# A query block in a free output bank in place of unread products

## The edit

Block 6 is made ahead of the loop, after block 5, in the second bank of O (columns 512 to 1023), where the twelve unread products stood. Step 0 makes block 7, step 1 makes none, and from step 2 on step g makes block g + 6, as before. The later handling of block 6 on ScalarE, VectorE and GpSimd moves from step 1 to step 0, that of block 7 from step 2 to step 1. values(0) waits for the low half of block 6 before it writes the second bank of O. Of weight quarter 2, groups 0 and 1 stay ahead of the loop, and groups 2 and 3 move behind the exponentials (ScalarE) and probabilities (VectorE) of step 0.

```diff
         def qbank(u):
+            if u == 6:
+                return O[:, 512:1024]
...
+        def query_at(g):
+            return 6 + g if g < 2 else g + 5 if 3 <= g < STEPS - 5 else None
...
-                if 6 <= u < 20:
+                if u == 6:
+                    pe.wait_ge(k_lo, 2)
+                    pe.wait_ge(v_lo, 2)
+                elif 6 < u < 20:
                     pe.wait_ge(q_lo, u - 1)
...
+                    if t == 2 and g == 0:
+                        pe.wait_ge(q_lo, 7)
...
             queries(5)
-            pe.wait_ge(q_lo, 4)
-            for i in range(12):
-                nc.tensor.matmul(S[:, 0:512], onesb[:, :], wq_w(0, i % DC, 0), start=True, stop=True)
+            queries(6)
...
-                if g + AHEAD < STEPS:
+                if g == 0:
+                    queries(7)
+                elif 2 <= g < STEPS - AHEAD:
                     queries(g + AHEAD)
...
-            for c in range(DC):
+            for c in range(2):
                 query_weight(2, c)
...
-                if g >= 1 and g + 5 < STEPS:
-                    query_squares(g + 5)
+                if g >= 1 and query_at(g) is not None:
+                    query_squares(query_at(g))
                 for half in range(2):
                     exponentials(g, half)
-                if g >= 1 and g + 5 < STEPS:
-                    query_high(g + 5)
+                if g == 0:
+                    query_squares(6)
+                    for c in range(2, DC):
+                        query_weight(2, c)
+                if query_at(g) is not None:
+                    query_high(query_at(g))
...
-            for c in range(DC):
+            for c in range(2):
                 query_weight(2, c)
...
-                if g >= 1 and g + 5 < STEPS:
-                    query_low(g + 5)
+                if g >= 1 and query_at(g) is not None:
+                    query_low(query_at(g))
...
                 probabilities(g, 1)
+                if g == 0:
+                    for c in range(2, DC):
+                        query_weight(2, c)
+                    query_low(6)
...
-                if g >= 1 and g + 5 < STEPS:
-                    query_norm(g + 5)
+                if query_at(g) is not None:
+                    query_norm(query_at(g))
```

## What the kernel has to compute

```python
xn = _layernorm(x, g_norm)
q = xn @ Wq                                   # (4, 512, 16*128)
k, v = split(xn @ Wkv)                        # (4, 512, 128) each
q = _l2norm(q * SCALE) * s;  k = _l2norm(k) * s
sim  = jnp.einsum('bhid,bjd->bhij', q, k)
attn = jax.nn.softmax(sim, axis=-1)
out  = jnp.einsum('bhij,bjd->bhid', attn, v)
out  = _layernorm(concat_heads(out) @ Wout, g_out)
```

## Baseline

| What | Value |
|---|---|
| time, median of 3 runs | 946.43 us (945.17 to 948.02) |
| time of the profiled execution | 945.24 us |
| its span in the profile | 943.4 us |
| TensorE (PE) busy | 916.5 us, 97% |
| VectorE (DVE) busy | 703.6 us, 75% |
| ScalarE (ACT) busy | 617.1 us, 65% |
| GpSimd (POOL) busy | 329.7 us, 35% |

### Its profile

The page is one execution under the profiler, slowest core; times in us unless marked ns, Lnnn a source line. Parts: engine busy times, 40 slices in busy tenths (PEclk is TensorE's granted clock), DMA queues, the critical chain, the costliest instruction groups (busy, mean ns, idle before and its releaser), DMA issues.

```text
span 943.4 us, 19284 instructions
## 1 busy us (share of the span) xinstructions
PE 916.5 (97%) x6651; PEld 521.0 (55%) x6651; DVE 703.6 (75%) x1543; ACT 617.1 (65%) x1574; POOL 329.7 (35%) x455
## 2 busy tenths in 40 slices
PE   5999999999999999999999999999998999999996
PEld 4466676655656555655665655566544444444443
DVE  7799978787786777787666767688475458877785
ACT  4877777767776756776667665766302259988582
POOL 3578867223332314323232323221042021322232
PEclk9999999999999999999999999999999999999999
DMA  9746546677866654554625343446976998443353
GB/s 252 164 99 132 127 102 117 142 203 178 208 169 162 152 130 114 121 129 108 137 67 132 97 119 97 110 118 142 217 194 149 222 199 171 112 97 94 90 129 90
DMA packets 303680, 131.87 MB, mean 140 GB/s; under 512 B 273184, under 2 KB 277792, under 8 KB 303584
## 3 DMA queue, kind: packets, MB, share of 16 engines
q1 hardware_dynamic: 299504, 117.25, 55.8%
q0 software_dynamic: 4080, 13.39, 4.0%
HBM read 42.76 MB, written 21.51 MB: 68 GB/s over the span
## 4 chain that ended last, share of the span: by engine, by line
PE 77%; SPq 6%; DVE 5%; DMA 2%; ACT 2%; issue 2%; POOL 1%; DVEq 0%; POOLq 0%; ACTq 0%
PE S L262 6%; PE S L260 6%; PE S L261 6%; PE O L642 6%; PE O L646 6%; PE O L644 6%; PE QB L260 5%; PE QB L262 5%; PE QB L261 5%; PE OUTB L261 5%; PE OUTB L262 5%; PE OUTB L260 5%; PE S L771 4%; PE OUTB L805 4%; SPq L479 2%
## 5 line engine op out<-in xcount | busy, mean ns | idle before, releaser
L642 PE MATMUL O<-V,P 128*128 128x129 f16 x1024 | 176.5, 220 | 1.3 <-DVE P L1291 1.2
L646 PE MATMUL O<-V,P 128*128 128x129 f16 x1024 | 176.5, 220 | 0.0
L644 PE MATMUL O<-V,P 128*128 128x128 f16 x1024 | 176.4, 219 | 0.0
L1289 DVE CAST P<-P 128x1024 bf16<-128x1024 f32 x128 | 93.7, 732 | 108.3 <-ACT P L947 108.2
L1291 DVE TENSOR_TENSOR P<-P 128x1024 f16<-128x1024 f32 x128 | 160.8, 1256 | 4.4
L947 ACT ACTIVATE P<-S,cst 128x1024 f32<-128x1024 f32 x128 | 142.5, 1114 | 28.5 <-PE S L262 27.0
L1658 POOL TENSOR_SCALAR qst<-qs 128x4 f32<-128x4 f32 x64 | 14.7, 230 | 340.1 <-ACT junk L930 340.1
L930 ACT ACTIVATE junk<-QB 128x128 bf16<-128x128 f32 x208 | 54.6, 278 | 100.4 <-PE QB L262 100.3
L958 ACT ACTIVATE OTOK<-O,rd 128x128 f16<-128x128 f32 x256 | 80.6, 376 | 43.1 <-DVE rd L1296 42.7
L642 PEld LDWEIGHTS O<-V,P 128*128 128x128 bf16 x1024 | 100.3, 98 | 9.5 <-DVE P L1291 2.3
L644 PEld LDWEIGHTS O<-V,P 128*128 128x128 bf16 x1024 | 100.2, 98 | 7.2
(11 more groups left out here) (282 smaller groups left out, 1990.7 us busy)
## 6 DMA issues: line engine op xcount, KB each, us to landing
SIDE<-in_L_ffn_w_dram SPq DMA_DIRECT2D x64, 256.0 KB, 3.0
OTA<-sorted_rows SPq DMA_DIRECT2D x4, 1028.0 KB, 7.0
OTA<-in_L_attn_Wq_dram SPq DMA_DIRECT2D x4, 1024.0 KB, 7.3
SIDE<-in_L_attn_Wout_dram SPq DMA_DIRECT2D x16, 256.0 KB, 3.0
SIDE<-in_ctx_dram SPq DMA_DIRECT2D x16, 256.0 KB
ctx_split<-SIDE SPq DMA_DIRECT2D x16, 256.0 KB, 2.5
ROWB<-in_x_dram SPq DMA_DIRECT2D x16, 256.0 KB, 3.2
w_tern<-SIDE SPq DMA_DIRECT2D x32, 128.0 KB, 3.0
```

Of the source, the lines that this page charges most:

```text
L642: nc.tensor.matmul(o, ph(g)[:, a:a + P], V[:, b % 2, j, 0:129], start=j == 0, stop=False)
L644: nc.tensor.matmul(o[:, 0:128], ph(g)[:, a:a + P], V[:, b % 2, j, 160:288], start=False, stop=False)
L646: last = nc.tensor.matmul(o, pl(g)[:, a:a + P], V[:, b % 2, j, 0:129], start=False, stop=j == NT - 1)
L1289: nc.vector.tensor_copy(ph(g)[:, cols], P32[:, cols]).then_inc(p_hi, 1)
```

## Timing with the edit

About level: a run takes 0.5% more time than it did.

The change makes the kernel slower: 951.22 us (median of 11 runs, 948.90 to 956.66) against 947.25 us (945.17 to 952.02, 11 runs). The ratio is 1.005, with a 95% interval of 1.0033 to 1.0067, or 3.1 to 6.3 us. The profiled execution took 951.26 us, span 949.5 us.

The account below looks back on a forecast made before the run. TensorE (97% busy) was taken as the bound: 2.6 us fewer products plus the 1.16 us wait gave at most 3.8 us, mostly given back, leaving 0.2 to 0.9 us. Forecast 945.7 us, range 943.8 to 947.3.

Parts of the forecast that it names:

- The unread products give way to a block that fits before the transposes: TensorE ahead of the loop: a 2.6 us query block fits before 39.5 us, so step 1 has 2.6 us less.
- The wait of 1.16 us ahead of values(0): TensorE in step 0: moving half the weight quarter finishes the probabilities some 1.8 us sooner, so this wait goes.
- GpSimd's weight between the two norms: GpSimd: the first output weight, 4.4 us, holds the seventh norm to about 51 us and query_low(7) to about 52.4.
- the chain itself: Late seventh norm on GpSimd delays query_low(7) on VectorE; values(1) on TensorE starts at 55.6 to 56.3 us.
- VectorE's idle time: VectorE, gapless before, was to stand idle for about 1 us because query_low(7) comes late.
- The 4.4 us for the weight between them: GpSimd: the time the prediction took for one output weight, placed between the norms of blocks 6 and 7.
- The strongest way to slower: GpSimd's weight work stretches, the norm comes 2 us later still, values(1) starts at 58 us; the kernel takes 948 us.
- slower by over 0.3%: Whole kernel: the outcome of a time more than 0.3% longer than before, given a chance of 0.03.
- the prediction's own sum: TensorE: at most 3.8 us to be won, most of it given back, leaving 0.2 to 0.9 us.
- Behind that TensorE works without waits: TensorE after values(1): works without waits as before, and neither gains nor loses more.

## Afterwards

### Why the prediction was wrong

It forecast next to no difference, 945.7 us in a range of 943.8 to 947.3; the kernel took 951.2 us and became 0.5% slower.

**The main cause.** The change makes query block 7 one step earlier, so that in step 1 ScalarE's high half and VectorE's low half of it stand in those engines' order ahead of work that TensorE needs at once: the second half of the probabilities and the low part of head 0, without which values(1) can't start. At that place the norm of block 7 isn't there yet, since GpSimd reaches it only after the first output weight. Everything behind waits, and TensorE stands idle for 5.8 us ahead of values(1), where before the change it waited for nothing. With the high and low half of block 7 moved behind the high and low parts of head 0, same work and same late norm, the kernel took 945.2 us beside 950.7 us for the change on the same chip, and that wait was 1.7 us. With GpSimd's first output weight alone put back ahead of the norms, the wait was 2.8 us and the kernel took 948.3 us, 1.9 us above the kernel before; the change stood 4.0 and 4.5 us above it in its two measurements.

Point by point:

- *The unread products give way to a block that fits before the transposes, so scores(0) starts no earlier; step 1 loses 2.6 us of products.* Right: scores(0) still waits for the transposes, 0.74 us, and the missing block is worth 2.59 us.
- *The wait of 1.16 us ahead of values(0) goes, a short one for query_low(6) comes inside it, values(0) ends 0.8 us earlier.* Right in kind; it ended 0.4 us earlier, counted from the start of scores(0), the first product of the loop (39.49 us before, 41.72 us after), with 0.75 us of wait inside.
- *GpSimd's weight between the two norms holds the norm of block 7 to about 51 us, VectorE idles about 1 us, values(1) starts at 55.6 to 56.3 us after a wait of about 3 us.* This step failed, by its size; the chain itself was the one that the prediction had named. Counted from scores(0), the norm of block 7 was to end about 11.5 us later and ended after 14.1 us; values(1) was to start after 16.1 to 16.8 us and started after 19.96 us, behind a wait of 5.8 us. The term that was too small is VectorE's idle time: it lost 0.75, 0.91 and 2.02 us in three gaps, 3.7 us in all and not 1. The first two came with the norm of block 6: ScalarE waited 1.52 us for it ahead of query_high(6), and the exponentials of step 1 stand behind that. The last came with the norm of block 7. The prediction named no price for the norms; one took 1.3 us ahead of the loop, and these two took 2.6 and 2.7 us on GpSimd. The 4.4 us for the weight between them were not too low (3.8 us).
- *The strongest way to slower: the norm comes 2 us later still, values(1) starts at 58 us, 948 us.* The norm did come later, by 2.6 us, but not because the weight work stretched: the weight was 0.6 us shorter than its price, and the norms themselves were longer. With the start of scores(0) as before, values(1) would have started at 59.5 us. All of slower by over 0.3% was given a chance of 0.03, though by the prediction's own sum only 0.2 to 0.9 us of gain was left and a late norm on GpSimd set it.
- *Behind that TensorE works without waits and neither gains nor loses more.* The first half holds: from block 8 to the end of the span it is 884.2 us before and 883.5 us after. But values(1) itself lost time, which the prediction had put at nothing. After 5.8 us without a product the granted clock was 0.50, that is 1.2 GHz, and values(1) took 4.3 us in one profile and 5.1 us in another, where it takes 2.7 us at 2.4 GHz. With 24 products that nothing reads put into that wait, the clock stayed at 1.00 and values(1) took 2.7 us from the same start. So 1.6 to 2.4 us of the loss is the clock, by the traces; the time of the kernel with the filled wait (950.4 us) doesn't resolve so small a part.

The Trainium skill, page "TensorE: Matmul & The Clock Gate", Part 1, says that the default state of the array's clock is throttled and activity releases it; the pair of traces, 0.50 behind an idle wait and 1.00 behind a filled one, agrees.

What stays open: with GpSimd's weight put back the trace shows the start of block 8 within 0.1 us of before, counted from scores(0), yet the median was 1.9 us higher, in an interval from 0.1 to 3.4 us. Nor does any run show why the two norms were longer; what the traces suggest is told in the last section.

### What to carry to other kernels

A step that is done earlier takes its place in the order of every engine it passes, and where its input is late, it holds work behind it that has no need of it. So read each engine's order after the change and ask of every wait in it what stands behind; a piece that is merely prepared ahead of need belongs behind the piece that the bottleneck engine waits for. And where an idle stretch of TensorE grows, price the clock of the work after it too, by rows at both levels.

### What the runs showed that was not expected

The same norm operation on GpSimd (128x4 values) took 1.01 us ahead of the loop and 1.99 and 2.02 us in steps 0 and 1 after the change:

```profile
38.84 1.01 POOL L1677 TENSOR_TENSOR rn<-qst,half 128x4 f32<-128x4 f32 x1
```

In both slow cases a VectorE subtraction of two 1,024-column inputs had started just before it (47.27 against 47.37 us, 53.69 against 53.79 us), and the norm ended about 0.9 us after that one (48.50 and 54.91 us; 49.36 and 55.81 us). It looks as if the small operation waited for the large one. The same two lengths came back in the other kernels that kept this order. With the weight put back ahead of the norms, the norm's first operation, 0.19 us long ahead of the loop, started 0.36 us behind such a subtraction, took 0.92 us and ended 0.05 us after it. No run isolated the effect.

The Trainium skill, page "SBUF — State Buffer", sections "Who interferes with whom" and "Summary: rules for kernel authors", says that a VectorE instruction with two inputs in SBUF contends with a GpSimd instruction that reads SBUF, and that the second to issue is blocked until the first is done; the trace agrees, with 2.0 us for 1.0.

TensorE's clock fell within one wait of 5.8 us and was back at 1.00 by block 8; across the wait of 2.8 us, with the weight put back, it stayed at 1.00. But in the kernel with block 7 back in step 1 it fell to 0.50 ahead of the loop, 0.5 us behind the end of a wait of 2.98 us; ahead of that wait stood twelve short products (1.5 us) and a wait of 1.53 us. How long a wait may last without that, these rows don't show.
